# First layer's attention: the context products of a tile before the transpositions of the same step

### What does this kernel compute?

```python
def _L0_attn_ref(x, wqkv, wo):
    b, s, _ = x.shape
    qkv = jnp.einsum('bsh,hf->bsf', x, wqkv).reshape(b, s, 3, H, D)
    q, k, v = (qkv[:, :, 0], qkv[:, :, 1], qkv[:, :, 2])
    q = rope_alternate(q, pos)
    k = rope_alternate(k, pos)
    q = q / jnp.sqrt(jnp.float32(D)).astype(q.dtype)
    logits = jnp.einsum('bqhd,bkhd->bhqk', q, k)
    causal = jnp.where(jnp.tril(jnp.ones((s, s), dtype=bool))[None, None], 0.0, NEG_INF)
    probs = jax.nn.softmax(logits + causal, axis=-1)
    ctx = jnp.einsum('bhqk,bkhd->bqhd', probs, v).reshape(b, s, H * D)
    return jnp.einsum('bsf,fh->bsh', ctx, wo)
...
x = x + ga * _L0_attn_ref(h, L0_attn_wqkv, L0_attn_wo)
```

### Which lines change?

In a step of TensorE's program, `context(p)` is issued after the scores and the job and ahead of the transposition of the inverse and of the probabilities, where it was issued last. The other engines' programs are unchanged.

```diff
                     run(jobs[n])
+                p = tile_at(n, CONTEXT + U - 1)
+                if p is not None:
+                    context(p)
                 p = tile_at(n, CONTEXT)
                 if p is not None and inv_at[p][1] == 0:
                     wait_turn_bank(inv_at[p][0])
                     turn_inverse(p).then_inc(t_done, 1)
                 if 0 <= n - TURN < ITEMS:
                     turn(n - TURN)
-                p = tile_at(n, CONTEXT + U - 1)
-                if p is not None:
-                    context(p)
```

### What does the profiler show before the change?

The page is one execution under the profiler, slowest core; times in us unless marked ns, Lnnn a source line. Parts: engine busy times, 40 slices in busy tenths (PEclk is TensorE's granted clock), DMA queues, the critical chain, the costliest instruction groups (busy, mean ns, idle before and its releaser), DMA issues. The chain is left out here.

```text
span 1297.2 us, 25798 instructions
## 1 busy us (share of the span) xinstructions
PE 1103.7 (85%) x9455; PEld 746.2 (58%) x9455; DVE 847.1 (65%) x1785; ACT 673.7 (52%) x1493; POOL 343.5 (26%) x362
## 2 busy tenths in 40 slices
PE   5799999999999999999958899487888888531898
PEld 4476777767677677777755796332333332331577
DVE  5787777777787777777743233688888883354343
ACT  3766666666666666666632112336777678400221
POOL 3433222222222222220014002380111111102672
PEclk9899999999999999999978999799999999655899
DMA  4101510010001001010014594122200000030342
GB/s 154 34 17 25 188 25 10 17 18 17 14 6 25 9 18 18 2 26 10 1 42 160 155 296 148 30 34 34 35 2 2 2 2 2 7 115 2 79 75 30
DMA packets 61987, 61.22 MB, mean 47 GB/s; under 512 B 17280, under 2 KB 52016, under 8 KB 61744
## 3 DMA queue, kind: packets, MB, share of 16 engines
q1 hardware_dynamic: 53776, 51.94, 15.1%
q0 software_dynamic: 4352, 5.38, 2.2%
q10 hardware_dynamic: 3744, 2.36, 0.6%
HBM read 40.51 MB, written 13.71 MB: 42 GB/s over the span
## 5 line engine op out<-in xcount | busy, mean ns | idle before, releaser
L717 ACT ACTIVATE prob<-score,negmax 128x128 f32<-128x128 f32 (+7 forms) x256 | 191.9, 749 | 41.1 <-DVE negmax L604 38.0
L604 DVE TENSOR_REDUCE negmax<-score 128x1 f32<-128x128 f32 (+7 forms) x256 | 192.1, 750 | 21.5 <-PE score L486 19.0
L1658 ACT ACTIVATE PT<-st 128x512 f32<-128x512 f32 (+3 forms) x360 | 154.8, 503 | 58.0 <-PE st L1560 55.2
L501 PE MATMUL probT_ps<-identf,prob 128*128 128x128 f32 x1152 | 175.2, 276 | 9.8 <-DVE probT L559 8.2
L501 PEld LDWEIGHTS probT_ps<-identf,prob 128*128 128x128 f32 x1152 | 129.5, 141 | 58.0 <-issue 47.0
L522 PE MATMUL ctx_ps<-probT,V 128*64 128x128 f32 x2304 | 154.0, 278 | 0.0
L1709 DVE TENSOR_REDUCE parts<-mx 128x2 f32<-128x1024 f32 (+3 forms) x160 | 137.4, 900 | 25.1 <-PE mx L1536 24.0
L559 ACT COPY probT<-probT_ps 128x128 f32<-128x128 f32 (+3 forms) x192 | 87.0, 453 | 125.0 <-PE probT_ps L501 87.5
L559 DVE COPY probT<-probT_ps 128x128 f32<-128x128 f32 (+3 forms) x192 | 112.2, 585 | 58.7 <-PE probT_ps L501 41.3
L522 PEld LDWEIGHTS ctx_ps<-probT,V 128*64 128x64 f32 x2304 | 123.1, 136 | 21.1 <-issue 20.0
L678 POOL TENSOR_TENSOR parts<-turned,parts 128x512 f16<-128x512 f32 x56 | 65.1, 1162 | 226.3 <-ACT parts L698 226.3
(11 more groups left out here) (293 smaller groups left out, 1977.6 us busy)
## 6 DMA issues: line engine op xcount, KB each, us to landing
w_expert<-stacked SPq DMA_DIRECT2D x24, 768.0 KB, 4.6
Qs<-QK SPq DMA_DIRECT2D x16, 256.0 KB, 3.7
stacked<-L_ffn_W SPq DMA_DIRECT2D x2, 2048.0 KB, 12.5
Qs<-QK SPq DMA_DIRECT2D x16, 128.0 KB, 2.6
Qs<-QK SPq DMA_DIRECT2D x32, 64.0 KB, 2.2
stacked<-L_ffn_W SPq DMA_DIRECT2D x8, 256.0 KB, 5.6
w_up<-L_ffn_w SPq DMA_DIRECT2D x8, 256.0 KB, 3.6
w_down<-L_ffn_w SPq DMA_DIRECT2D x8, 256.0 KB, 4.6
```

Source lines behind the costliest of these rows:

```text
L501: last = pe.transpose(probT_ps[q % 2][:, (j % 4) * P:(j % 4 + 1) * P], prob[m % 2][:, j * P:(j + 1) * P], c.identf[:])
L604: dve.tensor_reduce(negmax[:, m % 4:m % 4 + 1], score[m % 2][:, 0:width[m]], AX_X, ALU.max, negate=True).then_inc(maxed, 1)
L717: act.activation(prob[m % 2][:, 0:width[m]], score[m % 2][:, 0:width[m]], ACT.Exp, bias=negmax[:, m % 4:m % 4 + 1], accum_out=total[:, p % ...
L1658: act.activation(PT[e % RINGS][:, r, 0:width], score_bank(n)[:, 0:width], ACT.Exp)\
```

### How long did it take before?

| | |
|---|---|
| time, median of 3 runs | 1301.08 us (1300.72 to 1303.81) |
| the profiled execution | 1298.97 us, its span 1297.2 us |
| TensorE busy in the span | 1103.7 us, 85% |
| VectorE, ScalarE, GpSimd busy | 65%, 52%, 26% |
| context products (L522), TensorE | 2304 matmuls, 154.0 us busy |
| transpositions of probabilities (L501), TensorE | 1152 matmuls, 175.2 us busy |
| first context product, last one | 55.3 us, 655.4 us |

### What happened to the run time?

Change in run time: +1.4%.

| | before | changed |
|---|---|---|
| time, median | 1300.9 us | 1318.52 us (1315.74 to 1321.76) |
| ratio to before | | 1.0139 (95% interval 1.011 to 1.0167) |
| span of the profiled execution | 1297.2 us | 1319.7 us |
| first to last context product | 55.3 to 655.4 us | 56.0 to 673.9 us |

The account below looks back on a forecast made before the run. TensorE, busy 97.98 of 100 us, was taken to bound the stage. The terms -4 + 2 + 4 = +2, less about 2 us for VectorE's catching up, gave no change that counts: 1300.5 us, range 1293 to 1308.

Parts of the forecast that it names:

- TensorE bounds the stage, and at most some 12 us can be returned: Over the stage's 600 us TensorE, busy 97.98 of 100 us, idles some 12 us, the most any reordering can return.
- A narrow context between two wide turns relieves the bank copies, 4 us: After wide even-step turns, a narrow context before the next wide turn saves 4 of 6.4 us of waits for VectorE's copy.
- The inverse sums stay where VectorE's queue sets them, and 2 us of the gain is lost there: At the inverse rows, 6.6 us of waits stay, and time won just ahead is partly waited there again: 2 us lost.
- the rotation that the forecast named: In VectorE's own queue, a rotation that was said to help set the 6.6 us of waits for inverse rows.
- Where ScalarE has a bank copy, values and high parts in a row, the exponentials come late: 14 groups of four steps, 0.3 us each, 4 us: In odd steps of 14 of 64 groups, exponentials end after the scores need them: 0.3 us each on average, 4 us lost.
- Less about 2 us for VectorE's catching up: Behind the stalls of late exponentials, VectorE catches up, taking about 2 us off the forecast sum of +2.
- The strongest way to the other side, ScalarE's queue late in most odd steps, 1309 us: ScalarE's queue turns late in most odd steps, each in 56 groups losing 0.15 us: 1309 us; chance of slower 0.30.

### Why was the prediction wrong?

The forecast was 1300.5 us, no change that counts; it came out at 1318.52 us. The main cause of the loss lies in the odd steps that hold a wide tile's context. There the transpositions now wait behind 1.3 to 2 us of context products, ScalarE's bank copy waits with them, and the copy of the values, ready but behind it in ScalarE's queue, keeps the bank that the next projection writes. In 13 places that projection waited 0.85 or 1.17 us ahead of its first weight load, and the steps with such projections lost 17.0 us. With the context moved in the wide tiles' steps alone the kernel took 1322.05 us (ratio 1.016), and with the values put ahead of the bank copy the changed kernel took 1306.57 us (1.0031).

A second queue took back most of what the change won. In the odd steps that hold a narrow tile's context the change saved 16.2 us, but there VectorE makes a tile's inverse row sums behind its bank copies, and the steps after, in which TensorE transposes them, lost 11.5 us. With the context moved in the narrow tiles' steps alone the kernel took 1297.0 us (0.9952), and with the sums put ahead of the bank copy the changed kernel took 1306.58 us (1.0032). With both queues reordered the changed kernel took 1294.14 us (0.9943) and the kernel before 1295.71 us (0.9947), so the two queues account for all of the 1.39%.

Point by point:

- *TensorE bounds the stage, and at most some 12 us can be returned.* The bound holds: TensorE was busy 97.98 of 100 us before and 95.87 after. No kernel here passed the ceiling either; the fastest was 0.57%, some 7 us, ahead of the kernel before. But the idle time was no measure of single steps: those that the narrow contexts relieve took 16.2 us less by themselves.
- *A narrow context between two wide turns relieves the bank copies, 4 us.* Right in mechanism, too small: the waits for VectorE's copy fell from 7.0 to 0.7 us, and the steps gained 16.2 us.
- *The inverse sums stay where VectorE's queue sets them, and 2 us of the gain is lost there.* Too small as well: the steps that transpose them lost 11.5 us in the changed kernel. In that queue it is the bank copy that counts, not the rotation that the forecast named: with the sums put ahead of the copy alone, their waits went from 12.4 us to nothing.
- *Where ScalarE has a bank copy, values and high parts in a row, the exponentials come late: 14 groups of four steps, 0.3 us each, 4 us.* **This is the step that failed.** The queue and the count were right: 13 waits were measured, and the fourteenth place, at the end, has no projection behind it. The instruction that waits was the wrong one. I followed the queue to its end, the exponentials, and overlooked what its middle releases: the values' copy frees the bank, and the projection that overwrites it follows the transpositions closely, ahead of the scores that need the exponentials (with both queues reordered it started 0.66 us after the transpositions had begun, at 500.79 and 500.13 us). Its weight loads waited 13.0 us in all, 1.0 us on average, where I had 0.3. The steps with these projections lost 17.0 us in all, of which putting the values first gave 10.7 back. The wait that I had priced is there too, hidden behind this one: with the values put first, scores waited 2.6 us for exponentials, 8 times, between 60 and 600 us.
- *Less about 2 us for VectorE's catching up.* No run shows such a return. The steps in their groups changed by -16.2, +11.5, +17.0 and +3.8 us, 16.0 us in sum, where the forecast had -4, +2 and +4, less 2.
- *The strongest way to the other side, ScalarE's queue late in most odd steps, 1309 us.* Right in engine and direction, not in place and size: the loss came behind 13 steps, and the half of the odd steps with narrow contexts is a gain by itself. Its sum is also short by its own words: each of the 56 groups has two odd steps, so 0.15 us in each would be 16.8 us, or 1317 us. That this lies near the measured time is chance.

In a step of the changed kernel the trace shows ScalarE idle for 2.48 us, of which 2.08 us with the values ready, until the copy in front of them could start. The Trainium skill, in "TensorE: Matmul & The Clock Gate" (Architectural detail: the array is 16× 32×32, not 1× 128×128), says that ScalarE and VectorE take their queues strictly in order. The runs agree on both: the edit of the order alone moved the time by 1.08% on ScalarE and by 1.07% on VectorE.

### What carries over to other kernels?

When an instruction moves later, follow every engine that waits for it, and in each in-order queue price every instruction behind the waiting one by its own consumer; here the first consumer to run dry set the loss, not the last. Put work that is ready (freeing a bank, making a small operand) ahead of a copy that waits on another engine. Try a move step by step: here one half of the same change won 0.5% and the other lost 1.6%.

### What did the runs show of the hardware?

TensorE's idle time is not what a wait costs. In the 13 steps in which the projection waited, the matmuls show 10.0 us of idle time and the weight loads 13.0 us. In the step shown the time from mark to mark grew from 1.74 us (353.55 to 355.29) to 2.95 us (362.37 to 365.32), that is by 1.21 us, for a matmul wait of 1.00 us: idle time counts from the end of the matmul before (362.59), but the kernel before had started its projection 0.06 us after the start of that matmul.

At the transpositions the gap is larger. Their idle time fell by 7.6 us (first line before, second changed), where the steps gained 16.2 us:

```profile
L501 PE MATMUL probT_ps<-identf,prob 128*128 128x128 f32 x1152 | 175.2, 276 | 9.8 <-DVE probT L559 8.2
...
L501 PE MATMUL probT_ps<-identf,prob 128*128 128x128 f32 x1152 | 178.0, 280 | 2.2 <-DVE probT L559 0.9
```

Not all of that gap is waiting. In 14 of the 56 steps that gained, neither matmuls nor weight loads show a wait for another engine, in either kernel, and each is shorter by 0.10 us all the same. One of them, before and changed, from mark to mark (2.73 and 2.64 us):

```profile
304.74 0.22 PE L486 MATMUL score<-causal,identb 128*128 128x128 bf16 x1
304.90 0.95 PE L501 MATMUL probT_ps<-identf,prob 128*128 128x128 f32 x7
305.79 0.88 PE L522 MATMUL ctx_ps<-probT,V 128*64 128x128 f32 x12
306.60 0.61 PE L484 MATMUL score<-QK 128*128 128x512 f16 x2
...
307.47 0.22 PE L486 MATMUL score<-causal,identb 128*128 128x128 bf16 x1
...
313.38 0.22 PE L486 MATMUL score<-causal,identb 128*128 128x128 bf16 x1
313.53 0.88 PE L522 MATMUL ctx_ps<-probT,V 128*64 128x128 f32 x12
314.34 0.98 PE L501 MATMUL probT_ps<-identf,prob 128*128 128x128 f32 x7
315.16 0.59 PE L484 MATMUL score<-QK 128*128 128x512 f16 x2
...
316.02 0.22 PE L486 MATMUL score<-causal,identb 128*128 128x128 bf16 x1
```

The transpositions took 0.89 us from their start to the start of the context behind them, but 0.82 us to the start of the scores; why is not shown. Over 56 steps 0.10 us each would be, as an estimate, some 5 of the 16.2 us. The Trainium skill, in "Perfetto Trace Analysis" (Tensor Engine Instruction), says that TensorE's end times are modelled and not observed; that fits the rest, but no run here separates it from other reasons. Starts of one fixed instruction per step were the safer measure.
